# Node biases added by TensorE in PSUM, and the counting row of layer 1's one-hot comparison placed in PSUM

## What was changed

The biases b2 and mb4 are loaded as one row each. In block_product, TensorE first multiplies a column of ones by that row, repeated over the four tiles, into the PSUM bank (512 columns wide), and the four products accumulate onto it. The five VectorE additions of b2 before the first sweep and the addition of mb4 in each block are gone. Before the sweep of layer 1, VectorE copies the counting row into a PSUM bank that only layer 0 uses otherwise, and the comparison of layer 1 reads it there; in layer 0 it reads it in SBUF as before. The declarations of semaphores are cut.

```diff
--- before.py
+++ after.py
@@ -136,9 +136,10 @@
         m4_s = sb("m4_s", [P, HID])
         b1_s = sb("b1_s", [P, 1])
         mb3_s = sb("mb3_s", [P, 1])
-        b2_s = sb("b2_s", [ROWS, HID])
+        b2_s = sb("b2_s", [1, HID])
         mb1_s = sb("mb1_s", [ROWS, HID])
-        mb4_s = sb("mb4_s", [ROWS, HID])
+        mb4_s = sb("mb4_s", [1, HID])
+        ones_row = sb("ones_row", [1, ROWS])
         mb2_s = sb("mb2_s", [1, HID])
         psum = ctx.enter_context(nc.psum_tensor("psum", [P, 8, 512], F32))
 
...
@@ -168,6 +169,7 @@
         ps_c = psum[:, 2, 0:BN]
         ps_a, ps_b = psum[0:ROWS, 6, :], psum[0:ROWS, 7, :]
         ps_w4 = psum[0:ROWS, 6, :]
+        ps_iota = psum[:, 7, 0:WINDOW]
 
         def node_tiles(ap, j0, n):
             return ap[0:ROWS, bass.ds(j0 * HID, n * HID)]
...
@@ -329,8 +330,8 @@
                               (m1a_s[:, :], m1[0:HID, :]), (m1b_s[:, :], m1[HID:2 * HID, :]),
                               (m2_s[:, :], m2), (m3a_s[:, :], m3[0:HID, :]), (m3b_s[:, :], m3[HID:2 * HID, :]),
                               (m4_s[:, :], m4), (b1_s[:, :], b1), (mb3_s[:, :], mb3), (mb2_s[:, :], mb2),
-                              (b2_s[:, :], b2.partition_broadcast(ROWS)), (mb1_s[:, :], mb1.partition_broadcast(ROWS)),
-                              (mb4_s[:, :], mb4.partition_broadcast(ROWS))):
+                              (b2_s[:, :], b2), (mb1_s[:, :], mb1.partition_broadcast(ROWS)),
+                              (mb4_s[:, :], mb4)):
                 sp.dma_start(tile, src).then_inc(weights_loaded, 16)
             for r in range(RING):
                 sp.dma_start(win_b[WINDOW:P, r, :], m1[2 * HID:2 * HID + N_EF, :]).then_inc(weights_loaded, 16)
...
@@ -426,6 +427,7 @@
                            pattern=[[BN, OCTETS + 1], [0, OCTET]], base=0, channel_multiplier=0,
                            allow_small_or_imprecise_dtypes=True).then_inc(consts_ready, 1)
             nc.gpsimd.memset(ones_h[:, :], 1.0).then_inc(consts_ready, 1)
+            nc.gpsimd.memset(ones_row[:, :], 1.0).then_inc(consts_ready, 1)
             nc.gpsimd.memset(ident[:, :], 0.0).then_inc(ident_zero, 1)
             nc.gpsimd.memset(ident_h[:, :], 0.0).then_inc(ident_zero, 1)
             nc.gpsimd.memset(zeros, 0.0).then_inc(zeros_ready, 1)
...
@@ -733,7 +735,7 @@
             nc.vector.tensor_copy(span_i[:, :], span_max[:, :]).then_inc(span_ready, 1)
 
 
-            dve.wait_ge(consts_ready, 3)
+            dve.wait_ge(consts_ready, 4)
             last = OCTET * OCTETS - LAST_LEAD
             nc.vector.tensor_tensor(slack[:, LEAD:last], chunk_lo[0:1, LEAD:last],
                                     start_node[:, 0:last - LEAD], ALU.subtract).then_inc(span_steps, 1)
...
@@ -766,9 +768,10 @@
 
                 dve.wait_ge(summed[layer], RING + chunks_summed)
                 dve.wait_ge(rel_ready[layer], q * N_CHUNKS + c + 1)
+                iota = ps_iota if layer else iota_w
                 nc.vector.tensor_tensor(onehot[0:rows, r % 2, 0:k, :],
                                         rel[0:rows, r % 2, 0:k].unsqueeze(2).broadcast_to([rows, k, WINDOW]),
-                                        iota_w[0:rows, :].unsqueeze(1).broadcast_to([rows, k, WINDOW]),
+                                        iota[0:rows, :].unsqueeze(1).broadcast_to([rows, k, WINDOW]),
                                         ALU.is_equal).then_inc(onehot_ready[layer], 1)
 
             def mix(layer, q, i, r):
...
@@ -809,11 +812,7 @@
 
                 dve.wait_ge(h2_ready, j + 1)
                 xb = node_tiles(node_x, j * BT, BT)
-                nc.vector.tensor_tensor(xb, xb, h_buf, ALU.add).then_inc(xh_step, 1)
-                dve.wait_ge(xh_step, j + 1)
-                xv = xb.rearrange("p (j f) -> p j f", f=HID)
-                nc.vector.tensor_tensor(xv, xv, mb4_s[:, :].unsqueeze(1).broadcast_to([ROWS, BT, HID]), ALU.add
-                                        ).then_inc(xh_ready, 1)
+                nc.vector.tensor_tensor(xb, xb, h_buf, ALU.add).then_inc(xh_ready, 1)
 
             def keep_ab(j):
                 dve.wait_ge(a_done, j + 1)
...
@@ -895,20 +894,16 @@
             first_windows(0)
 
             dve.wait_ge(weights_loaded, 16 * N_WEIGHTS)
-            for n in range(PIECES):
-                dve.wait_ge(h_ready, act_blocks_done(n))
-                dve.wait_ge(pool_h_ready, n + 1)
-                if n == PIECES - 1:
-                    dve.wait_ge(dve_h_ready, 1)
-                xv = node_tiles(node_x, n * PIECE_TILES, PIECE_TILES).rearrange("p (j f) -> p j f", f=HID)
-                nc.vector.tensor_tensor(xv, xv, b2_s[:, :].unsqueeze(1).broadcast_to([ROWS, PIECE_TILES, HID]),
-                                        ALU.add).then_inc(bias_added, 1)
+            dve.wait_ge(h_ready, act_blocks_done(PIECES - 1))
+            dve.wait_ge(pool_h_ready, PIECES)
             dve.wait_ge(acc_zeroed, 1)
 
             dve.wait_ge(zeros_stored, 16)
-            dve.wait_ge(bias_added, PIECES)
             edge_sweeps(0, block_part0, (4, 6, 7), {0: (4,), 1: (6, 7)})
 
+            dve.wait_ge(b_ready, done(BLOCKS))
+            nc.vector.tensor_copy(ps_iota, iota_w[:, :]).then_inc(iota_placed, 1)
+            dve.wait_ge(iota_placed, 1)
             dve.wait_ge(c_ready, done(BLOCKS))
             edge_sweeps(1, block_part1, (4,), {1: (4,)})
 
...
@@ -916,7 +911,7 @@
         @block.tensor
         def _(pe):
             pe.wait_ge(weights_loaded, 16 * N_WEIGHTS)
-            pe.wait_ge(consts_ready, 3)
+            pe.wait_ge(consts_ready, 4)
             pe.wait_ge(ident_ready, 2)
             for layer in range(2):
 
...
@@ -991,11 +986,13 @@
                 nc.tensor.matmul(ps_proj2, m3b_s[:, :], sums2[:, :], start=True, stop=True).then_inc(updated, 1)
 
 
-            def block_product(j, into, weights, finished):
-
+            def block_product(j, into, weights, bias, finished):
+
+                nc.tensor.matmul(into.rearrange("p (j f) -> p j f", f=HID), ones_row[:, :],
+                                 bias[:, :].unsqueeze(1).broadcast_to([1, BT, HID]), start=True, stop=False)
                 for t in range(BT):
                     last = nc.tensor.matmul(into[:, t * HID:(t + 1) * HID], u_buf[:, t * ROWS:(t + 1) * ROWS],
-                                            weights, start=True, stop=True)
+                                            weights, start=False, stop=(t == BT - 1))
                 last.then_inc(finished, 1)
 
             def turn_h(j):
...
@@ -1028,7 +1025,7 @@
                     pe.wait_ge(u_ready, j + 1)
 
                     pe.wait_ge(ht_copied, done(j))
-                    block_product(j, ps_w2, w2_s[:, :], w2_done)
+                    block_product(j, ps_w2, w2_s[:, :], b2_s, w2_done)
                 if s == 5:
                     turn_h(j)
                 if s == 6:
...
@@ -1041,7 +1038,7 @@
                     pe.wait_ge(v_ready, j + 1)
 
                     pe.wait_ge(y_ready, done(j))
-                    block_product(j, ps_w4, m4_s[:, :], w4_done)
+                    block_product(j, ps_w4, m4_s[:, :], mb4_s, w4_done)
 
             def edge_sweeps(layer, block_part, parts, last_parts):
 
```

More of the change, by code:

```diff
@@ L196, in gnn_kernel @@
         consts_ready = sem("consts_ready")
+        iota_placed = sem("iota_placed")
         ident_zero = sem("ident_zero")
@@ L209, in gnn_kernel @@
         h_stored = sem("h_stored")
-        bias_added = sem("bias_added")
         summed = sems("summed", 2)
@@ L238, in gnn_kernel @@
         h2_ready = sem("h2_ready")
-        xh_step = sem("xh_step")
         xh_ready = sem("xh_ready")
```

## The program it belongs to

```python
h = relu(layernorm(x))
x_edge = h[src] * (edge_attr_6 @ W_rbf.T)             # layer 0
out = zeros_like(h).at[dst].add(x_edge)
x = x + (silu(out @ W1.T + b1) @ W2.T + b2)

h = relu(layernorm(x))
m = silu(concat(h[src], h[dst], edge_attr_16) @ M1 + mb1) @ M2 + mb2   # layer 1
agg = segment_sum(m, dst)
x = x + (silu(concat(h, agg) @ M3 + mb3) @ M4 + mb4) + h
```

## Baseline

| | |
|---|---|
| median of 3 runs | 4103.5 us (4098.97 to 4103.73) |
| span of the profiled execution | 4098.0 us |
| GpSimd busy | 3050.5 us (74%) |
| TensorE busy | 3010.3 us (73%) |
| VectorE busy | 1296.8 us (32%) |
| ScalarE busy | 776.7 us (19%) |
| chain that ended last, by engine | GpSimd 71%, issue 25%, everything else 1% or less each |
| granted clock of TensorE: 90 to 1000, 1000 to 2020, 3000 to 4080 us | 0.66, 0.60, 0.83 of full speed |
| TensorE busy, 3000 to 4080 us | 795.44 us (74%) |
| VectorE: one-hot comparison, one chunk | 1.09 us, 392 of them |
| VectorE: add h, then add mb4, one block (layer 0) | 0.68 and 0.69 us |
| TensorE: one product of 500 columns behind the sweep of layer 0 (128x500 f32) | 1.03 us |
| end of layer 0's gathers to the first gather of layer 1 | 28.61 us idle on GpSimd |

### Its profile

The page is one execution under the profiler, slowest core; times in us unless marked ns, Lnnn a source line. Parts: engine busy times, 40 slices in busy tenths (PEclk is TensorE's granted clock), DMA queues, the critical chain, the costliest instruction groups (busy, mean ns, idle before and its releaser), DMA issues.

```text
span 4098.0 us, 57740 instructions
## 1 busy us (share of the span) xinstructions
PE 3010.3 (73%) x18158; PEld 2735.5 (67%) x18158; DVE 1296.8 (32%) x2524; ACT 776.7 (19%) x1499; POOL 3050.5 (74%) x3166
## 2 busy tenths in 40 slices
PE   0877778778787787787767777777777777777777
PEld 0766767667676676776756666666666666666666
DVE  6233333333333333333322222222222222222222
ACT  2011011101101010110122222222222222222222
POOL 5777777777777777777757777777777777777776
PEclk9966565665655556656678888888888888888887
DMA  6222222222222222222222222222222222222222
GB/s 150 56 61 60 66 61 60 63 63 61 60 63 63 61 61 65 61 61 63 64 58 65 69 67 67 67 69 67 67 66 69 67 67 66 69 67 66 67 69 56
DMA packets 257701, 271.20 MB, mean 66 GB/s; under 512 B 117080, under 2 KB 203266, under 8 KB 257604
## 3 DMA queue, kind: packets, MB, share of 16 engines
q0 software_dynamic: 100096, 205.00, 19.2%
q1 hardware_dynamic: 144348, 59.42, 6.2%
q10 hardware_dynamic: 13225, 6.40, 0.6%
HBM read 244.89 MB, written 25.66 MB: 66 GB/s over the span
## 4 chain that ended last, share of the span: by engine, by line
POOL 71%; issue 25%; SPq 1%; PE 1%; DMA 1%; POOLq 0%; DVE 0%; ACT 0%; DVEq 0%; ACTq 0%
POOL gath L461 71%; SPq L318 1%; SPq L182 0%; POOLq L470 0%; DMA node_x<-in_x 0%; PE psum L971 0%; POOLq L459 0%; PE psum L997 0%; DVE stats L651 0%; DMA gath<-h_table,idst 0%; DMA idst<-in_ids 0%; DMA hi_row<-hi_table 0%; DMA gath<-a_table,idst 0%; PE psum L1017 0%; PE psum L1024 0%
## 5 line engine op out<-in xcount | busy, mean ns | idle before, releaser
L461 POOL DMA_INDIRECT gath<-a_table,idst x1564 | 1524.9, 975 | 504.9 <-issue 476.3
L461 POOL DMA_INDIRECT gath<-h_table,idst x1564 | 1496.5, 957 | 492.7 <-issue 476.0
L971 PE MATMUL psum<-onehot,gath 128*128 128x112 f32 x6256 | 1237.4, 379 | 454.4 <-DVE gath L781 453.3
L971 PEld LDWEIGHTS psum<-onehot,gath 128*128 128x128 f32 x6256 | 1163.7, 286 | 495.2 <-DVE gath L781 494.9
L781 DVE TENSOR_TENSOR gath<-gath,psum 128x1024 f32<-128x1024 f32 x392 | 477.5, 1218 | 2685.6 <-DMA gath<-h_table,idst 1223.8
L952 PE MATMUL psum<-w_rbf_s,lhs 6*128 6x128 f32 x3128 | 594.0, 362 | 75.7 <-DMA lhs<-in_rbf 75.7
L952 PEld LDWEIGHTS psum<-w_rbf_s,lhs 6*128 6x128 f32 x3128 | 545.0, 266 | 109.2 <-DMA lhs<-in_rbf 75.7
L935 PE MATMUL psum<-ident_h,onehot 128*112 128x128 bf16 x1564 | 166.5, 268 | 465.8 <-DVE onehot L769 465.8
L935 PEld LDWEIGHTS psum<-ident_h,onehot 128*112 128x112 bf16 x1564 | 138.8, 170 | 495.6 <-issue 495.6
L955 PE MATMUL psum<-win_b,lhs 128*128 128x128 f32 x3128 | 441.4, 298 | 2.8 <-ACT lhs L602 2.8
L769 DVE TENSOR_TENSOR onehot<-rel,iota_w 128x896 f32<-128x896 f32 x392 | 427.0, 1089 | 14.4
(11 more groups left out here) (85 smaller groups left out, 1474.3 us busy)
## 6 DMA issues: line engine op xcount, KB each, us to landing
gath<-h_table,idst POOLq DMA_INDIRECT x1564, 2.5
gath<-a_table,idst POOLq DMA_INDIRECT x1564
lhs<-in_ef SPq DMA_DIRECT2D x195, 64.0 KB, 2.0
win_b<-b_table SPq DMA_DIRECT2D x196, 56.0 KB, 1.8
idst<-in_ids SPq DMA_DIRECT2D x390, 8.0 KB, 1.6
node_x<-in_x SPq DMA_DIRECT2D x5, 1120.0 KB
b_table<-node_h ACTq DMA_DIRECT2D x25, 224.0 KB
a_table<-node_h SPq DMA_DIRECT2D x25, 224.0 KB
```

The source lines that it names most:

```text
L461: pool.indirect_dma_start(out=gath[0:rows, r, t, :], out_offset=None, in_=table, in_offset=bass.IndirectOffsetOnAxis(ap=idst[0:rows, r, t: ...
L971: last = nc.tensor.matmul(ps_sum, gath[0:rows, r, t, :], onehot[0:rows, r % 2, t, :], start=(t == 0), stop=(t == k - 1))
```

## Measured

The kernel now needs 1.5% less time.

The changed kernel takes 4037.69 us (median of 4 runs, 4034.71 to 4040.58) against 4101.24 us before (median of 4 runs): ratio 0.9846, 95% interval 0.9832 to 0.9860, or 63.5 us less. The spans of the two profiled executions differ by 62.4 us (4098.0 and 4035.6).

A forecast was written before the change was run, and what follows sets the result against it. The prediction took GpSimd's back-to-back indirect gathers to bound both edge sweeps. Its terms, 11 (start) + 45 (layer 1) + 3 (rest of layer 0) - 2 (bias products), gave 57 us saved and 4046 us, range 4034 to 4062.

The forecast's parts named there:

- The sign and the main cause: Whole kernel: faster, chance 0.95, because an operand in PSUM should leave GpSimd's gathers free of VectorE's hold.
- Layer 1, forecast 45 us: Sweep of layer 1: nearly all of about 47 us of gather excess goes once the comparison reads PSUM, say 45.
- The start, forecast 11.1 us: Start of layer 0: without the bias addition over node_x, the first gather's 12.06 us shrinks by about 11.1 us.
- The rest of layer 0, forecast 3 us: Layer 0 after the first gather: the second addition per block (mb4) goes, for about 3 us.
- The bias product, forecast 1 us behind each layer: Last block behind each sweep: TensorE's bias product lies in the open, costing about 1 us each, 2 us together.
- That the comparison would hold GpSimd whatever its second operand (4091 us): Rival, sweeps: PSUM does not help, only some 12 us gained, about 4091 us; no chance of its own given.
- That TensorE, fed faster, would drop to its lower clock in layer 1: Layer 1: clock falls from 0.83 to 0.6, busy share 102%, end near 4130 us; chance of slower 0.03.

## Review

### Why the prediction was right

**The sign and the main cause: right.** The main cause is that VectorE's comparison in layer 1 no longer has both operands in SBUF, and so no longer holds the indirect gathers on GpSimd, which set the pace of the kernel. With the counting row alone put back in SBUF the kernel took 4087.45 us instead of 4037.69, and the mean gather of layer 1 went from 943 back to 975 ns. That is 49.8 of the 63.5 us gained.

By the Trainium skill, page "SBUF — State Buffer", section "SBUF: two separate sides", VectorE and GpSimd share one pair of SBUF ports as an exclusive lock, which a VectorE instruction takes with two SBUF inputs (then only against GpSimd work that reads SBUF) or in a 2-port mode. The traces agree on VectorE's side: an addition of 2.03 us with both operands in SBUF behind each comparison cost 171 us more than the same with one in PSUM. The section also says that whichever starts first keeps the pair for its whole instruction. On GpSimd's side the traces here do not agree, and the measurement decides: a comparison that starts under a running gather lasts 1.09 us, as does one whose row is in PSUM. Only a start at nearly the same moment costs VectorE something: 43 of the long additions with both operands in SBUF started within 0.01 us of a gather's start and took 2.05 to 2.07 us instead of 2.02, while the gather of 0.94 us ran on.

**Layer 1, forecast 45 us: measured 49.3.** The forecast took the excess of the mean gather (0.975 us) over an undisturbed one (0.945) over 1,564 gathers, 47 us, and left 2 of them in place as a margin. Nothing was left: the mean fell to 0.943, and no gather was over 0.97 us. This was the largest error. The time came out 8 us under the forecast of 4046, inside the range of 4034 to 4062; some 2 of the 8 come from the kernel before, which took 4101.2 us here and 4103.5 in the runs that the forecast went by.

**The start, forecast 11.1 us: measured 11.0.** The first gather had taken 12.06 us under the bias addition. It fell to 1.51, and the second gather lost its own hold of 0.41. With the five additions put back, and the bias product of layer 0 taken out, the first gather took 11.76 us again and the kernel 4045.85 us, so the additions made it long and not a cold queue. Of the 0.57 us that the first gather is still too long, 0.34 are what is left of the first comparison 0.13 us after the gather's start; 0.23 more are there in every trace, with the additions or without, and stay unexplained.

**The rest of layer 0, forecast 3 us: measured 3.9.** No run took the second addition of the blocks (mb4) back alone; that it is the cause was read from the trace before, where a gather that starts under it takes 1.20 us:

```profile
402.59 0.69 DVE L815 TENSOR_TENSOR node_x<-node_x,mb_s 125x512 f32 x1
402.90 1.20 POOL L461 DMA_INDIRECT gath<-h_table,idst  x1 [0.30 <-issue]
```

There 24 gathers of layer 0 start under such an addition and are 5.5 us too long in sum. In the changed kernel these are gone, and comparisons and additions of h that start in slightly other phases take about 1.5 of them back.

**The bias product, forecast 1 us behind each layer: mis-sized.** It takes 2.07 us, and the gap between the layers grew by 2.0. The forecast took a product of 500 columns at 1.03 us, which ran at TensorE's higher clock (granted 0.96 around it), while the same product a little earlier in the same trace took 2.04 (granted 0.50):

```profile
2053.34 2.04 PE L1024 MATMUL psum<-node_h,m3a_s 128*128 128x500 f32 x2
...
2073.76 1.03 PE L1024 MATMUL psum<-node_h,m3a_s 128*128 128x500 f32 x2
```

The bias product is the first work after a wait for ScalarE, at the lower of the two levels, 1.2 GHz (granted 0.50 of 2.4 GHz from 2044 to 2048 us, and 0.52 from 4026 to 4035 us). Inside the sweeps it costs nothing: the gathers of both layers still have only their issue between them. Behind the last block a better clock in other TensorE work made up for it, 11.0 us instead of 13.3 from the last gather's end. So it was luck that the two products together cost the 2 us that were forecast: one cost twice its forecast, and the other was hidden by a clock that nobody had counted on. TensorE stood idle for 1.57 us in front of the bias product behind layer 0, in a wait for values of ScalarE that this product does not read; issuing it ahead of that wait was not tried.

**The rivals.** That the comparison would hold GpSimd whatever its second operand (4091 us) is refuted by the run with the additional addition in PSUM, 4035.94 us. That TensorE, fed faster, would drop to its lower clock in layer 1 did not come: its granted clock there was 0.84 of full speed after and 0.83 before.

### What to carry to other kernels

Where indirect gathers of GpSimd set the pace, look for VectorE instructions with both tensor operands in SBUF and ask which gather starts under each; one operand in PSUM takes the hold away at no cost in VectorE's own time. The price is set by the phase and not by the busy time: before, the same 1.09 us comparison cost almost nothing per chunk in layer 0 and 0.25 us (49 us over 196 chunks) in layer 1, and moving it by 0.6 us in layer 0 cost 102 us. Price TensorE work that sits first behind a wait at its lower clock, as the bias product here, which took 2.07 us where 1.03 had been assumed. What sets the phase, and so why layer 1's comparisons came later than layer 0's, was not looked into.

### What the runs showed of the hardware that was not expected

- A hold is nearly exact: the gather is longer by what is left of the VectorE instruction 0.13 us after the gather's start. Where three one-operand instructions moved layer 0's comparison to 0.8 or 0.9 us after a gather, that formula gives 0.53 and 0.59 us on average, and so much was measured. Only the first gather of the program is 0.23 us longer than the formula gives, in all seven traces.
- A gather goes through when VectorE's instruction starts after it, or at the same moment. An addition of 2.06 us started 0.01 us before a gather, which took 0.94; the next, 1.25 us later, took 1.63. A start 0.08 us ahead is enough for the whole hold:

```profile
3827.09 2.02 DVE L778 TENSOR_TENSOR node_h<-iota_w 128x1792 f32<-128x1792 f32 x1
3827.16 2.75 POOL L463 DMA_INDIRECT gath<-a_table,idst  x1 [0.30 <-issue]
```

- One-operand VectorE instructions (three bn_stats of 0.2 us each) held no gather themselves: the gather that started 0.31 us ahead of them took 0.94 us. Nor do they hold one that starts under them, as far as their short times let it be seen: in the seven traces 85 gathers start under a bn_stats, the formula would have made them 0.03 to 0.15 us longer, and they took 0.94 us on average.
- The gap between the layers was 26.3 to 30.8 us in kernels with the same work in it, so 2 us of it are read safely only beside the instruction that causes them.
